# One program per engine for two neighbouring stages of a transformer kernel

**Profile.** How to read it: one execution, slowest core, us unless ns; L and a number is a source line. 1 busy time by engine, 2 the same in 40 slices (tenths; PEclk the granted TensorE clock), 3 DMA queues, 4 the chain that set the end, 5 groups by cost and what they waited for, 6 DMA issues and landing times. The chain is left out here.

```text
span 2189.7 us, 31509 instructions
## 1 busy us (share of the span) xinstructions
PE 1815.8 (83%) x11804; PEld 941.9 (43%) x11804; DVE 1740.0 (79%) x4783; ACT 1300.4 (59%) x1355; POOL 302.1 (14%) x360
## 2 busy tenths in 40 slices
PE   6999998897766679999999999999999988764930
PEld 2566755675421124444434444434444553332610
DVE  3777558778777789999999999999999889794632
ACT  1322122232226999999999999999999722010410
POOL 6000013000333000000000000000000000056046
PEclk9998999897778999999999999999999999866965
DMA  5501000000001100000000000000000000032732
GB/s 155 205 1 39 4 15 14 1 1 1 1 0 37 68 1 1 1 1 1 1 1 1 1 1 1 1 1 1 1 1 1 1 1 1 4 149 67 232 94 76
DMA packets 45801, 64.98 MB, mean 30 GB/s; under 512 B 7744, under 2 KB 35920, under 8 KB 44880
## 3 DMA queue, kind: packets, MB, share of 16 engines
q1 hardware_dynamic: 39472, 48.25, 6.6%
q0 software_dynamic: 6176, 14.71, 2.4%
HBM read 37.77 MB, written 23.07 MB: 28 GB/s over the span
## 5 line engine op out<-in xcount | busy, mean ns | idle before, releaser
L2025 ACT ACTIVATE KM<-KM 128x2048 f32<-128x2048 f32 x299 | 580.8, 2049 | 8.0 <-DVE KM L1844 8.0
L1844 DVE TENSOR_SCALAR KM<-big 128x512 f32<-128x512 f32 x1196 | 488.9, 479 | 16.8 <-PE bank L2174 10.7
L2174 PE MATMUL bank<-KM,w_a_wa 128*32 128x512 f32 x2736 | 366.8, 612 | 69.0 <-ACT KM L2025 50.4
L191 POOL TENSOR_TENSOR nrstd<-nrstd,minus_half 128x4 f32<-128x4 f32 (+1 forms) x80 | 78.5, 1005 | 1668.9 <-DVE nrstd L168 1668.7
L2025 ACT ACTIVATE aa_args<-aa_args 128x2048 f32<-128x2048 f32 x149 | 297.5, 2051 | 1.5 <-DVE aa_args L1844 1.5
L1844 DVE TENSOR_SCALAR aa_args<-big 128x512 f32<-128x512 f32 x596 | 244.3, 479 | 1.3 <-PE bank L2174 0.8
L2174 PE MATMUL bank<-aa_args,w_a_wa 128*32 128x512 f32 x1360 | 182.4, 612 | 29.3 <-ACT aa_args L2025 21.0
L2128 PEld LDWEIGHTS bank<-rf_wd,ST 128*128 128x128 f32 x992 | 120.4, 191 | 98.2 <-issue 85.6
L2174 PEld LDWEIGHTS bank<-KM,w_a_wa 128*32 128x32 f32 x2736 | 55.3, 109 | 206.1 <-ACT KM L2025 107.7
L2145 PE MATMUL bank_pair<-XT,rf_wgu 128*128 128x256 f32 x512 | 142.9, 404 | 1.0 <-DVE ST L1915 1.0
L2128 PE MATMUL bank<-rf_wd,ST 128*128 128x128 f32 x992 | 142.8, 287 | 0.4 <-DVE h L1930 0.3
(11 more groups left out here) (440 smaller groups left out, 2856.2 us busy)
## 6 DMA issues: line engine op xcount, KB each, us to landing
queues<-zeros SPq DMA_DIRECT2D x1, 8192.0 KB, 24.0
KM<-queues SPq DMA_DIRECT2D x32, 256.0 KB, 3.7
results<-KM SPq DMA_DIRECT2D x32, 256.0 KB, 3.6
w<-in_w SPq DMA_DIRECT2D x1, 4096.0 KB, 12.5
mf_tv<-in_task_W SPq DMA_DIRECT2D x1, 2048.0 KB, 9.5
la_v<-in_task_W SPq DMA_DIRECT2D x1, 2048.0 KB, 8.6
big<-XN SPq DMA_DIRECT2D x8, 256.0 KB, 2.7
rf_wgu<-in_wgu SPq DMA_DIRECT2D x1, 2048.0 KB, 8.4
```

The source lines that it names most:

```text
L191: self.nc.gpsimd.tensor_tensor(self.m.nrstd[s][:, 0:self.tiles], self.m.nrstd[s][:, 0:self.tiles], self.m.minus_half[:, 0:self.tiles], ALU ...
L1844: last = nc.vector.tensor_scalar(ARG(n, step)[:, cc, :], KU[:, i * T:(i + 1) * T], q, None, ALU.add)
L2025: last = nc.scalar.activation(ARG(n, step), ARG(n, step), ACT.Tanh)
L2174: last = nc.tensor.matmul(m.bank[g][32 * cc:32 * cc + 32, :], w["a_wa"][:, 30 - 2 * k:62 - 2 * k], ARG(n, step)[:, cc, :], start=k == 0, s ...
```

**Timings so far.**

| what | value |
|---|---|
| time, median of 3 runs | 2193.83 us (2190.69 to 2195.55) |
| profiled execution: its own time, span of the trace | 2191.52 us, 2189.7 us |
| TensorE (matmul) busy | 1815.8 us (83%) |
| VectorE busy | 1740.0 us (79%) |
| ScalarE busy | 1300.4 us (59%) |
| GpSimd busy | 302.1 us (14%) |
| 1870 to 1880 us: PE busy, VectorE busy, granted clock | 10.00 us, 6.68 us, 1.00 |
| 1890 to 1900 us: the same | 4.85 us, 9.60 us, 0.57 |

**Task.**

```python
h = h + _L2_attn_ref(_layernorm(h), ...)   # additive attention: exp(tanh(q_i + k_j) . Wa), normed, times x
h = h + _L2_ffn_ref(_layernorm(h), ...)    # 8 experts of 256 hidden units, the best 2 of each token weighted
h = h + _L3_attn_ref(_layernorm(h), ...)   # attention over the 8 entries of the batch, for each of 512 positions
h = h + _L3_ffn_ref(_layernorm(h), ...)    # 64 experts of bounded capacity

def _L3_attn_ref(emb, W, b):               # emb is (L=8, B=512, E=128), 8 heads of 16
    ft = jnp.einsum('lbe,oe->lbo', emb, W) + b
    q, k, v = ...                          # split by head
    scores = jnp.einsum('bld,bmd->blm', q, k) * scaling
    mask = scores == 0
    attn = softmax(where(mask, -inf, scores)), with 0 where mask
    out = jnp.einsum('blm,bmd->bld', attn, v)
```

**Modification.** The batch attention becomes a function that returns one program for each engine; the attention and expert stage calls each of them at the end of its own engine's program, in the same block. The end of the layer between them (semaphores cleared, all engines at a barrier) is gone. Three waits stand in its place on TensorE: before each half of the first chunk's head sums for four of the eight products, which now raise a semaphore; before the first head sums for the last read of the gate banks; and before the first chunk's values products for the last expert sum. The weight `c_gate` is loaded by the earlier stage. The rest of the batch attention is the same text, indented less.

```diff
-def attention_and_experts(ctx, nc, m):
+def batch_attention(ctx, nc, m, banks_summed, banks_gated, first_products):
...
+    return on_gpsimd, on_vector, on_scalar, on_tensor
+
+def attention_experts_and_batch_attention(ctx, nc, m):
...
-    ahead = [(n, *m.load(m.ctx, n)) for n in ("b_w", "b_col", "b_b", "first_row", "head_win")]
+    ahead = [(n, *m.load(m.ctx, n)) for n in ("b_w", "b_col", "b_b", "first_row", "head_win", "c_gate")]
...
+    products = Signal(ctx, nc, "bp_products", B)
+    batch_gpsimd, batch_vector, batch_scalar, batch_tensor = batch_attention(
+        ctx, nc, m, banks_summed=(h_sb.sem, h_sb.at(LAST, E)), banks_gated=(a1_sb.sem, a1_sb.at(LAST, EP)), first_products=products)
...
                 norm2.gpsimd(pool, n)
+            batch_gpsimd(pool)
...
-                                                BQ[:, l * P:(l + 1) * P].rearrange("p (o t) -> p o t", o=1).broadcast_to([P, B, P]), ALU.mult)
+                                                BQ[:, l * P:(l + 1) * P].rearrange("p (o t) -> p o t", o=1).broadcast_to([P, B, P]),
+                                                ALU.mult).then_inc(products.sem, 1)
...
             dve.wait_ge(h_sb.sem, h_sb.at(COUNT - 1, E))
+            batch_vector(dve)
...
                 units(COUNT - 1, CS + step)
+            batch_scalar(act)
...
                 units(COUNT - 1, (COUNT - 1) % 2, CS + step)
+            batch_tensor(pe)
...
         for c in range(NC_):
             for half in S:
                 if c:
                     pe.wait_ge(qk.sem, made(c, 4 * half + 4))
+                else:
+                    pe.wait_ge(first_products.sem, first_products.at(0, 4 * half + 4))
+                    pe.wait_ge(*banks_gated)
...
             if c == 0:
+                pe.wait_ge(*banks_summed)
                 values(0)
...
-LAYERS = [conv_attention_and_modulated_ffn, retention_and_balanced_experts, attention_and_experts,
-          batch_attention, capacity_mixture]
+LAYERS = [conv_attention_and_modulated_ffn, retention_and_balanced_experts, attention_experts_and_batch_attention,
+          capacity_mixture]
```

More of the change, by code:

```diff
@@ L1691, in places, with chunk, on_gpsimd, on_vector @@
         nc.vector.tensor_tensor(self.oh[:, :, :], self.ramp, self.over(self.place[:, :]), ALU.is_equal).then_inc(self.step.sem, 1)
-def attention_and_experts(ctx, nc, m):
+def batch_attention(ctx, nc, m, banks_summed, banks_gated, first_products):
+    S = range(2)
+    sig = lambda name, per: Signal(ctx, nc, "ba_" + name, per)
+    w = m.w
+    L = B
+    H4 = m.h[:, :, :].rearrange("p (l c) d -> p l c d", l=L)
+    PR = [m.big[:, l * L * D:(l + 1) * L * D] for l in range(L)]
+    o = L * L * D
+    V = [m.big[:, o + n * L * D:o + (n + 1) * L * D] for n in range(2)]
+    QT, KT = m.big[:, o + 2 * L * D:o + 3 * L * D], m.big[:, o + 3 * L * D:o + 4 * L * D]
+    QK = [m.KM[l // 4][:, 2 * (l % 4):2 * (l % 4) + 2, :].rearrange("p a t -> p (a t)") for l in range(L)]
+    SC, MK, EX, SH = m.t512a[0][:, :], m.t512a[1][:, :], m.t512b[0][:, :], m.t512b[1][:, :]
+    slot = lambda l: 2 * (l % 4) + l // 4
+    mx = ctx.sb("ba_mx", [P, L * NH])
+    some = ctx.sb("ba_some", [P, L * NH])
+    XN, XT = m.XN, m.XT
+    TURN = [m.bank[0], m.bank[1]]
+    QP, KP, VP = [m.bank[2], m.bank[3]], [m.bank[0], m.bank[1]], [m.bank[2], m.bank[3]]
+    SP, SPT, OUT = m.bank[4], m.bank[5], [m.bank[6], m.bank[7]]
+    norm = Norm(ctx, nc, m, "ba")
+    xt_ps, xt_sb, q_ps, q_sb, k_ps, k_sb, v_ps, v_sb = (sig(n, 2) for n in ("xt_ps", "xt_sb", "q_ps", "q_sb", "k_ps", "k_sb", "v_ps", "v_sb"))
+    qk, sc_ps, sh_sb, sct_ps, st, ex_in, ex_sb = sig("qk", L), sig("sc_ps", 2), sig("sh_sb", 1), sig("sct_ps", 1), sig("st", 8), sig("ex_in", 1), sig("ex_sb", 1)
+    pv, sum_ps, h_sb = sig("pv", L), sig("sum_ps", 2), sig("h_sb", 2)
+    norm_m = Norm(ctx, nc, m, "cp")
+    MX = [m.big[:, s * T:(s + 1) * T].rearrange("p (c d) -> p c d", c=NC_) for s in S]
+    mt_ps = Signal(ctx, nc, "cp_xt_ps", 2)
+    by_m = lambda v: v.rearrange("p (l m h) -> p l h m", l=L, m=L)
+    by_lh = lambda v: v.rearrange("p (l h) -> p l h", l=L)
+    wide_m = lambda v: v.rearrange("p (l o h) -> p l o h", l=L, o=1).broadcast_to([P, L, L, NH])
+    lmh = lambda v: v.rearrange("p (l m h) -> p l m h", l=L, m=L)
+    XC = [m.t512c[1][:, s, :] for s in S]
+    made = lambda c, k: qk.at(c - 1, k)
+    def chunk(c):
+        more = m.h_more[:, :, :].rearrange("p (l c) d -> p l c d", c=NC_)
+        return [more[:, 4 * s:4 * s + 4, c, :] for s in S]
+    def on_gpsimd(pool):
+        for c in range(1, NC_):
+            norm.gpsimd(pool, c - 1)
+        norm_m.gpsimd(pool, 0)
+    def on_vector(dve):
+        def add(c):
+            for half in S:
+                dve.wait_ge(sum_ps.sem, sum_ps.at(c, half + 1))
+                h = H4[:, 4 * half:4 * half + 4, c, :]
+                nc.vector.tensor_tensor(h, h, OUT[half][:, :].rearrange("p (l d) -> p l d", d=D), ALU.add).then_inc(h_sb.sem, 1)
+                if c == NC_ - 1 and half == 0:
+                    dve.wait_ge(h_sb.sem, h_sb.at(c, 1))
+                    norm_m.vector(dve, 0, norm_m.pair(0), MX)
+        for c in range(NC_):
+            for l in range(L if c else 0):
+                if l % 4 == 0:
+                    dve.wait_ge(q_sb.sem, q_sb.at(c - 1, l // 4 + 1))
+                if l == 0:
+                    dve.wait_ge(k_sb.sem, k_sb.at(c - 1, 2))
+                    dve.wait_ge(sc_ps.sem, sc_ps.at(c - 1, 2))
+                nc.vector.tensor_tensor(QK[l].rearrange("p (m t) -> p m t", m=L), KT.rearrange("p (m t) -> p m t", m=L),
+                                        QT[:, l * P:(l + 1) * P].rearrange("p (o t) -> p o t", o=1).broadcast_to([P, L, P]),
+                                        ALU.mult).then_inc(qk.sem, 1)
+            if c + 1 < NC_:
+                norm.vector_stats(dve, c, chunk(c + 1))
+                norm.vector_aggr(dve, c)
+            if c:
+                add(c - 1)
+            if c + 1 < NC_:
+                norm.vector_scale(dve, c, chunk(c + 1), XN)
+            n = [0]
+            def link(ins):
+                n[0] += 1
+                ins.then_inc(st.sem, 1)
+                dve.wait_ge(st.sem, st.at(c, n[0]))
+            dve.wait_ge(sct_ps.sem, sct_ps.at(c, 1))
+            link(nc.vector.tensor_scalar(MK, SPT[:, :], 0.0, None, ALU.is_equal))
+            link(nc.vector.scalar_tensor_tensor(SC, MK, -3e38, SPT[:, :], ALU.mult, ALU.add))
+            link(nc.vector.tensor_reduce(by_lh(mx[:, :]), by_m(SC), AX.X, ALU.max))
+            nc.vector.tensor_tensor(lmh(SC), lmh(SC), wide_m(mx[:, :]), ALU.subtract).then_inc(ex_in.sem, 1)
+            link(nc.vector.tensor_scalar(some[:, :], mx[:, :], -1e38, None, ALU.is_gt))
+            dve.wait_ge(ex_in.sem, ex_in.at(c, 1))
+            dve.wait_ge(ex_sb.sem, ex_sb.at(c, 1))
+            link(nc.vector.tensor_reduce(by_lh(mx[:, :]), by_m(EX), AX.X, ALU.add))
+            link(nc.vector.reciprocal(mx[:, :], mx[:, :]))
+            link(nc.vector.tensor_tensor(mx[:, :], mx[:, :], some[:, :], ALU.mult))
+            link(nc.vector.tensor_tensor(lmh(EX), lmh(EX), wide_m(mx[:, :]), ALU.mult))
+            dve.wait_ge(v_sb.sem, v_sb.at(c, 2))
+            for l in range(L):
+                pl = EX[:, slot(l) * L * NH:(slot(l) + 1) * L * NH].rearrange("p (n o) -> p n o", o=1).broadcast_to([P, L * NH, DH])
+                if c and l % 4 == 0:
+                    dve.wait_ge(sum_ps.sem, sum_ps.at(c - 1, l // 4 + 1))
+                nc.vector.tensor_tensor(PR[l].rearrange("p (n x) -> p n x", x=DH), V[c % 2].rearrange("p (n x) -> p n x", x=DH),
+                                        pl, ALU.mult).then_inc(pv.sem, 1)
+        add(NC_ - 1)
+        dve.wait_ge(h_sb.sem, h_sb.at(NC_ - 1, 2))
+    def on_scalar(act):
+        act.wait_ge(m.loaded["b_col"], 16)
+        def turned(c):
+            for s in S:
+                act.wait_ge(xt_ps.sem, xt_ps.at(c - 1, s + 1))
+                nc.scalar.copy(XT[s][:, :], TURN[s][:, :]).then_inc(xt_sb.sem, 1)
+        def project(c):
+            for s in S:
+                act.wait_ge(q_ps.sem, q_ps.at(c - 1, s + 1))
+                nc.scalar.activation(QT[:, s * T:(s + 1) * T], QP[s][:, :], ACT.Identity, bias=w["b_col"][:, 0:1]).then_inc(q_sb.sem, 1)
+            for s in S:
+                act.wait_ge(k_ps.sem, k_ps.at(c - 1, s + 1))
+                nc.scalar.activation(KT[:, s * T:(s + 1) * T], KP[s][:, :], ACT.Identity, bias=w["b_col"][:, 1:2]).then_inc(k_sb.sem, 1)
+            values(c)
+        def values(c):
+            for s in S:
+                act.wait_ge(v_ps.sem, v_ps.at(c, s + 1))
+                nc.scalar.copy(V[c % 2][:, s * T:(s + 1) * T], VP[s][:, :]).then_inc(v_sb.sem, 1)
+        for c in range(NC_):
+            act.wait_ge(sc_ps.sem, sc_ps.at(c, 2))
+            nc.scalar.copy(SH, SP[:, :]).then_inc(sh_sb.sem, 1)
+            if c == 0:
+                values(0)
+            if c + 1 < NC_:
+                turned(c + 1)
```

(166 more changed lines are left out.)

**Outcome.** The edit hardly moved the run time (-0.24%).

The changed kernel took 2187.95 us in the median of 22 runs, the kernel before 2193.43 us in 22 runs beside them. The ratio is 0.9976, with a 95% interval of 0.9967 to 0.9985: 5.3 us gained (2193.43 x 0.0024), between 3.3 and 7.2. One run of the changed kernel was in a slow state, at 9485.68 us; the ratio leaves it out, and the median of the other 21 is 2187.29 us.

A forecast was written before the change was run, and what follows sets the result against it. The border between the stages was taken as bound by a chain across engines, not one engine; the first sum over exponentials starting at 1787.8 instead of 1791.88 gains 4.1 us, giving 2189.8 us, range 2187.0 to 2192.6.

The forecast's parts named there:

- VectorE's wait ended by TensorE, not by its own earlier start: First chunk's exponential: ScalarE's copy hangs on TensorE, moving it 4.3 us; VectorE's 2.36 us wait shrinks to about 0.8.
- Both chains meet after the change: Before the first exponential: VectorE's mask chain ready near 1787.0 us, ScalarE's at 1786.8 at best; sum over exponentials starts 1787.8.
- The clock: First head sums on TensorE: 3.64 us instead of 5.00, without the 2.96 us idle time and lower clock.
- The reverse case named in the forecast: Lower clock: first head sums still 5.00 us, gain about 3.0; later three chunks paying 1.36 each, about 2194.9 us.
- After it everything only shifts: Behind the first sum over exponentials: everything only moves earlier by the 4.1 us gained.

**Why the prediction was right, and where it was off.**

The forecast was 2189.8 us, 4.1 us below the 2193.83 then known, with a range of 2187.0 to 2192.6. The kernel took 2187.95 us against 2193.43 beside it. In the traces the border itself gave 4.21 us; two smaller shifts behind it, told below, were not forecast, and the range was wide enough to hold them.

**The main cause.** The first step of the batch attention hangs on the end of its first head sums on TensorE, and the barrier held these back. Counted from the start of the last 16 down products of the expert stage on TensorE, the head sums ended after 10.01 us before and end after 5.62 us now. Of these 4.39 us, 3.03 are an earlier start (1.98 instead of 5.01 us) and 1.36 a shorter run (3.64 instead of 5.00 us). 4.21 of them reach the next step, VectorE's sum over the exponentials, which starts after 12.99 us instead of 17.20; the other 0.18 are lost because VectorE's own chain is then the later one. In the six traces where TensorE was late, that sum came 7.16 to 7.20 us behind the end of the head sums, whether the delay was the barrier, a single meeting, a wait, or added products.

**VectorE's wait ended by TensorE, not by its own earlier start: right.** The forecast said that ScalarE's exponential stands behind a copy that hangs on TensorE, and that this, not VectorE's norm, set the time. With TensorE held back by a wait, and VectorE free to start 1.4 us sooner, nothing of the gain was left: the head sums ended after 11.77 us, and the sum over the exponentials started 7.18 us behind them, after 18.95 us.

**Both chains meet after the change: right.** The forecast had VectorE's subtraction let the exponential start at 1787.0 us on the time axis of before, and ScalarE's copy at 1786.8. In the trace after, the copy ends at 1795.87 and the subtraction at 1795.92 (1795.23 + 0.69), which are 1786.82 and 1786.87 on that axis. Holding VectorE's norm back by 1.46 us, with TensorE free, cost 1.42 us. So a further cut at TensorE's head sums alone should bring nothing here, and one at VectorE's norm alone 0.2 us at most (12.99 less 5.62 + 7.18).

**The clock: right in this trace.** The forecast took the head sums at 3.64 us, since TensorE would not stand idle. They took that, at a granted clock of 1.00. That the clock is a price of its own, and the delay another, was told apart by products added ahead of the head sums, so that TensorE was late without standing idle: with the end of the head sums 3.42 us later, at a granted clock of 1.00, the sum over the exponentials came 3.25 us later. The reverse case named in the forecast, a lower clock in the first and in the later chunks, did not come about: all four chunks' head sums took 3.64 us each. The Trainium skill (TensorE: Matmul & The Clock Gate, Part 1) gives the clock two levels, 1.2 and 2.4 GHz, the lower one after idleness. The traces agree: behind 2.96 us of idle TensorE the granted clock is 0.50 (the lower level) for the first 2.80 of the head sums' 5.00 us and 1.00 (the upper) from there on, and after 1.51 us of idleness it is 1.00 throughout.

**The barrier or the clearing of semaphores: not separated in the forecast.** With one meeting of the engines at the block's end and no clearing, the sum over the exponentials started after 16.73 us: the meeting alone carries 3.74 of the 4.21, and 0.47 are left for the clearing and the second meeting (0.81, had the head sums taken the 5.00 us of before instead of 5.34). What made it dear is that TensorE, done 1.36 us ahead of VectorE's last sums (it ended 2.05 us after the start of the down products, VectorE 3.41), had to wait for them, and that the clock fell meanwhile. That the head sums wait for the last read of their own banks and not for the last expert sum is worth 1.38 us of it: with the latter wait and no barrier, the sum over the exponentials started after 14.37 us.

**"After it everything only shifts": not quite.** The next barrier, at the end of the batch attention, grew: ScalarE's idle time ahead of the next stage was 0.84 us before, and 1.21 in the trace after and in all but one of the others, where it was 1.20. That takes back about 0.4 us. The semaphores of both stages are now cleared there in one go. With one meeting put back at the border and the clearing left at the later barrier it was 1.21 too, which fits this reason; no run tests it alone.

The last stage was shorter. From the start of its first ScalarE instruction to the start of ScalarE's activation for the last expert it took 182.03 us before and 182.39 with one meeting put back at the border, but 180.57 to 180.65 in the six traces without a meeting there (180.60 in the changed kernel). TensorE's clock rose sooner in these six: in the stretch from 113 to 120 us behind that start the granted clock (the number after POOL) was 0.85 before, 0.81 with the meeting put back and 1.00 in all six. Before, and after:

```profile
2026.21:2033.21 7.00, 7.00 (x54) 4.08 (x52) 3.13 (x7) 3.19 (x7) 0.00 (x0) 0.85 0.66 213
2031.13:2038.13 7.00, 7.00 (x62) 4.35 (x62) 4.40 (x10) 3.62 (x8) 0.00 (x0) 1.00 0.63 189
```

Why the clock rose sooner was not tested, and two traces with a meeting against six without are too few to rule out chance.

**The size in the timed runs: above the forecast, and in part open.** The timed gain is 5.3 us with an interval of 3.3 to 7.2; it holds the 4.21 us of the border and the 3.8 that are left when the 0.4 is taken off. From the start of the last down products to the end of the span the profiled executions took 415.02 us before and 409.47 after. Those 5.55 us are the 4.21 of the border and, in the main, the shorter last stage. Whether the timed gain has the same parts is open, because single traces scatter by as much: from the sum over the exponentials to the end of the span eight of them took between 393.59 and 397.98 us, the kernel before 397.82 and the changed one 396.48. The chance of a gain over 0.2%, which the forecast put at 0.41 for a gain of 0.19%, stands at just such an edge: the measured gain is 0.24%, and its interval of 0.15 to 0.33% holds 0.2%.

**What to carry to other kernels.**

A barrier between two stages can be dear where the engine that starts the next stage is not the one that ends the last: here TensorE was done 1.36 us ahead of VectorE, and the barrier, with the clock that fell meanwhile, made that into 4.4 us at the end of the first matrix step. Give each engine one program through both stages, and make its first instruction wait for just what it reads and overwrites (its products, the last read of its banks), since waiting for the stage's last result gave back 1.38 us of 4.21. Measure such a change by a stretch of the trace between two fixed instructions, because the span of one execution moved by more than the gain in code that the change doesn't touch; and look at the later stages too, because such a stretch shows nothing of what the change does there.

**What was not expected of the hardware.**

How long TensorE's clock stays down does not follow the idle time ahead alone. The granted clock over the same 32 records of head sums was either 0.50 or 1.00, and the sums took longer by about half of the time that they ran at 0.50: by 1.36 us for 2.80 us of it after 2.96 us of idleness (5.00 us instead of 3.64), by 1.70 for 3.41 after 2.18 (5.34 us), by 2.90 for 5.89 after 3.18 (6.54 us), and by nothing after 1.51 (3.64 us). These are one trace each. The stretches at 0.50 (length; PE, PEld, DVE, ACT, POOL busy; granted clock; DMA share, GB/s), first in the kernel before, then with one meeting put back at the border, then with TensorE held by a wait:

```profile
1779.08:1782.49 3.41, 2.80 (x16) 0.92 (x20) 2.45 (x20) 0.00 (x0) 0.57 (x1) 0.50 0.07 14
1780.20:1783.61 3.41, 3.41 (x20) 1.08 (x16) 2.44 (x21) 0.00 (x0) 1.50 (x2) 0.50 0.02 5
1781.95:1788.78 6.83, 5.89 (x28) 1.58 (x32) 3.74 (x25) 0.00 (x0) 1.98 (x2) 0.50 0.01 2
```

The head sums start at 1779.69, 1780.02 and 1782.89 us: in the first and the third the clock falls while TensorE is still idle, in the second only after it is at work again. A product in f32 shows two records in the trace (26 added products made 52), which made one experiment's delay twice the intended one.
